# Attention in one fused kernel: reciprocal denominators and key norms travel as one turned row, and the work within a step is reordered

## The chip, the cores and the metric

One Trainium2 chip, one core, a hand-written kernel of 82,882 instructions. The metric is the device time of one execution in microseconds. The kernel before takes 3782.97 us (median of three runs, 3777.54 to 3786.43). Engines: TensorE (PE, with its weight loads as PEld), VectorE (DVE), ScalarE (ACT), GpSimd (POOL) and SyncE (SP), which here only issues DMAs.

## The reference

One layer: layer norm, cross attention of 32 x 64 queries over a context of 1601 rows, a gated recurrence, and a mixture of experts. Only the attention stage matters here. With `B` = 32 batches, 16 query heads, 4 key/value heads, head size 128 (all products in float32):

```python
q = rms_norm((x_normed @ Wq).reshape(B, 64, 16, 128), q_norm_w)
k = rms_norm((ctx @ Wk).reshape(B, 1601, 4, 128), k_norm_w)      # norm over the 128 of a head
v = (ctx @ Wv).reshape(B, 1601, 4, 128)
scores = einsum('bqhd,bkhd->bhqk', q, repeat(k, 4)) / sqrt(128)
out = einsum('bhqk,bkhd->bqhd', softmax(scores), repeat(v, 4))
```

## The kernel before, in words

Four stages follow one another: queries, attention, recurrence, experts. The attention stage (`attention_stage`, L354 to L1027) lasts from about 177 to 3100 us. Its work is cut into steps, one for each batch `b` and key/value head `h` (0 to 3); the four query heads of a key/value head form 256 query rows, two tiles `q` of 128. A step is a software pipeline over three heads at once: it computes the scores of head `h`, adds up probabilities times values of head `h - 1`, and projects keys of head `h + 2` and values of the next pair of heads. Each step has seven slots `j` = 0 to 6, and every engine has its own written-out order of operations within a slot; semaphores tie the engines together. All is float32: an operand is split into a high and a low part (`_hi`, `_lo`), and three products of parts are added.

What the slots hold, by engine:

- TensorE (L1007 on): in slot `j` it turns a slot of probabilities (`turn_probs`, L989: two tiles of 128 keys; slot `j + 1` of head `h - 1`, and in `j` = 6 slot 0 of head `h`), computes a piece of scores (`score_piece`, L975; a piece is 416 keys, pieces `c` = 0 to 3), projects a piece of keys (`project_keys`, L934, in the slots of `KEY_AT`), adds values (`add_values`, L1006), projects values (`project_values`, L953, two tiles of keys in the slots of `VALUE_AT`; four slots in even steps, three in odd ones, the last of these a single short tile), and in `j` = 0 sums the squares of the keys across partitions (`fold_sums`, L963). The keys have one PSUM bank, `kT_ps`.
- ScalarE: copies turned probabilities out of PSUM (`pT`, L769), the exponentials (L731, two halves for each `q`, slots of `EXPS`), copies keys (`kT_raw`, L742), values (`v_hi`, L753), the high part of the next batch's context (`c_hi`, L720) and of the queries (L726).
- VectorE: `pT` low part (L882), scaling of scores by the key norms while they leave PSUM (`scale_scores`, L867, reads `krb`), the cast `kT_hi` (L798), `v_lo` (L831), the sums of squares by blocks of 32 (L805), `k_ms` (L815), the denominators and their reciprocal (L838, L843), and in `j` = 6 `output` (L852), which frees the bank `o_ps` for the next step's first `add_values`.
- GpSimd: squares of the keys (L672), `kT_lo` (L679), `c_lo` (L658), `q_lo` (L664), and the power -0.5 of the key norms (`inverse_norms`, L686).
- SyncE: everything that goes through memory. Denominators and key norms have one number for each column, while the operations need them along the free axis in all partitions. So both are stored to a scratch tensor and come back broadcast to 128 partitions: `rden` by one DMA with a column for each query tile (L599) and one broadcast of 128 KB (L614), the norms turned by VectorE (`turn_norms`, L822), stored by four DMAs (L606) and broadcast in two halves of 416 KB (L625). SyncE also loads the context of the next batch (L571, 1602 KB, in step `h` = 0) and its queries (L577, step 1), and stores the output (L631). Its waits are served in the order in which they stand.

The context of the next batch is split in step `h` = 1, one quarter in each slot that also projects keys:

```python
KEY_AT = {1: 0, 3: 1, 4: 2, 5: 3}
...
if project and j in KEY_AT and next_context(b, h):
    split_context(b + 1, KEY_AT[j])
```

The order in TensorE's slot, cut to what matters:

```python
if values:
    add_values(b, h, j)
if project and j in VALUE_AT[h % 2]:
    project_values(b, h, VALUE_AT[h % 2][j])
```

## Time and profile before

| | |
|---|---|
| median of three runs | 3782.97 us (3777.54 to 3786.43) |
| profiled execution, device time | 3789.14 us |
| its span, first to last instruction | 3787.3 us |
| mean granted TensorE clock | 0.950 |
| PE busy | 3295.6 us (87%) |
| DVE busy | 2475.3 us (65%) |
| POOL busy | 1996.8 us (53%) |
| ACT busy | 1879.6 us (50%) |
| DMA | 314.25 MB, mean 83 GB/s |

The busy time of an engine is the union of its instructions. A matmul's end is modelled, so TensorE at "busy" may still be at half its clock; the granted clock is listed beside it. In the list of waits, an idle stretch is put down to the operation whose semaphore came last. Idle time of an engine that is not the bottleneck costs nothing.

### The profile page before, as it was taken

The page shows a single profiled execution, that of the slowest core. Times are in us where ns is not written, and L with a number is a line of the kernel's source. Part 1 is how long each engine was busy: PE and PEld are TensorE (multiplying, and loading weights), DVE is VectorE, ACT ScalarE, POOL GpSimd, SP SyncE. Part 2 cuts the span into 40 slices and gives each one's busy share as a digit, 9 for nine tenths or more (in the row PEclk, how much of TensorE's full clock was granted, in tenths as well). Part 3 has the DMA queues.
Part 4 walks back from the last instruction along what each step waited for, and adds up shares of the span by engine and source line. Part 5 has one row for each costly group of instructions (what it writes and reads, how often), then busy time and mean ns, then how long its engine had stood idle before and what let it go on. Part 6 is the DMA issues. An engine that isn't in the chain of part 4 may idle for free. (4 is left out here: it accounts for less than half of the span.)

```text
span 3787.3 us, 82882 instructions
## 1 busy us (share of the span) xinstructions
PE 3295.6 (87%) x22408; PEld 3122.3 (82%) x22408; DVE 2475.3 (65%) x6787; ACT 1879.6 (50%) x3584; POOL 1996.8 (53%) x1719
## 2 busy tenths in 40 slices
PE   7689999999999999999999999999999976774364
PEld 5489999999999999999999999999999975763253
DVE  6567777777777777777777777777777753554022
ACT  5445555555555555555555555555555542221132
POOL 1365555555555555555555555555555512354686
PEclk9899999999999999999999999999999987986687
DMA  3322222222222222222222222222222117330487
GB/s 122 136 66 72 70 71 80 86 73 70 75 76 77 71 70 70 71 80 72 70 70 70 70 74 78 70 70 70 72 81 87 53 42 172 68 67 12 115 203 193
DMA packets 299051, 314.25 MB, mean 83 GB/s; under 512 B 132976, under 2 KB 250608, under 8 KB 298736
## 3 DMA queue, kind: packets, MB, share of 16 engines
q1 hardware_dynamic: 282608, 296.64, 26.3%
q0 software_dynamic: 16384, 16.89, 2.5%
q8 instruction: 29, 0.48, 0.1%
q14 instruction: 30, 0.25, 0.0%
HBM read 261.43 MB, written 52.04 MB: 83 GB/s over the span
## 5 line engine op out<-in xcount | busy, mean ns | idle before, releaser
L672 POOL TENSOR_TENSOR attn_k_sq<-attn_kT_raw 128x416 f32<-128x416 f32 (+1 forms) x512 | 483.8, 945 | 780.0 <-ACT attn_kT_raw L742 543.9
L1006 PE MATMUL attn_o_ps<-attn_pT,attn_v_hi 128*128 128x256 f32 (+1 forms) x3328 | 648.2, 286 | 91.4 <-DVE attn_oT L852 89.5
L769 ACT ACTIVATE attn_pT<-attn_pT 128x512 fp32r<-128x512 f32 (+1 forms) x896 | 504.7, 563 | 402.2 <-PE attn_pT L989 392.9
L1006 PEld LDWEIGHTS attn_o_ps<-attn_pT,attn_v_hi 128*128 128x128 f32 (+1 forms) x3328 | 556.7, 190 | 115.8 <-DVE attn_pT L882 84.3
L867 DVE CUSTOM_DVE_ANT_0 attn_probs<-attn_s,attn_krb 128x416 f32<-128x416 f32 (+1 forms) x1024 | 577.4, 564 | 69.2 <-PE attn_s L975 55.3
L882 DVE TENSOR_TENSOR attn_pT<-attn_pT 128x512 fp32r<-128x512 f32 (+1 forms) x896 | 570.5, 637 | 70.4 <-ACT attn_pT L769 62.5
L731 ACT ACTIVATE attn_probs<-attn_probs,attn_shift,attn_rqb 128x801 f32<-128x801 f32 (+1 forms) x512 | 540.1, 1055 | 150.0 <-DVE attn_shift L908 137.8
L686 POOL TENSOR_TENSOR attn_k_r<-attn_k_ms,attn_neg_half 128x13 f32<-128x13 f32 x128 | 310.8, 2428 | 502.5 <-DVE attn_k_ms L815 502.5
L753 ACT ACTIVATE attn_v_hi<-attn_v 128x512 fp32r<-128x512 f32 (+1 forms) x448 | 253.8, 566 | 583.8 <-PE attn_v L953 574.5
L831 DVE TENSOR_TENSOR attn_v_lo<-attn_v,attn_v_hi 128x512 fp32r<-128x512 f32 (+1 forms) x448 | 292.1, 652 | 376.9 <-ACT attn_v_hi L753 375.6
L989 PE MATMUL attn_pT<-attn_ident,attn_probs 128*128 128x128 f32 (+1 forms) x3328 | 512.3, 273 | 0.0
L679 POOL TENSOR_TENSOR attn_kT_lo<-attn_kT_raw,attn_kT_hi 128x416 fp32r<-128x416 f32 (+1 forms) x512 | 497.3, 971 | 0.3 <-DVE attn_kT_hi L798 0.3
L1006 PE MATMUL attn_o_ps<-attn_pT,attn_v_lo 128*128 128x256 f32 (+1 forms) x1664 | 467.3, 281 | 0.0
L989 PEld LDWEIGHTS attn_pT<-attn_ident,attn_probs 128*128 128x128 f32 (+1 forms) x3328 | 408.8, 141 | 19.3
L975 PE MATMUL attn_s<-attn_kT_hi,attn_q_hi 128*128 128x416 f32 (+1 forms) x1024 | 410.1, 400 | 1.2 <-DVE attn_piece_max L867 1.2
L798 DVE CAST attn_kT_hi<-attn_kT_raw 128x416 fp32r<-128x416 f32 (+1 forms) x512 | 252.3, 493 | 233.4 <-ACT attn_kT_raw L742 223.9
L953 PE MATMUL attn_v<-attn_wv_hi,attn_c_hi 128*128 128x256 f32 (+1 forms) x1664 | 336.8, 284 | 26.2 <-POOL attn_c_lo L658 26.2
L975 PE MATMUL attn_s<-attn_kT_lo,attn_q_hi 128*128 128x416 f32 (+1 forms) x1024 | 356.1, 348 | 0.0
L975 PE MATMUL attn_s<-attn_kT_hi,attn_q_lo 128*128 128x416 f32 (+1 forms) x1024 | 355.3, 347 | 0.0
L953 PE MATMUL attn_v<-attn_wv_hi,attn_c_lo 128*128 128x256 f32 (+1 forms) x1664 | 336.4, 284 | 0.0
L953 PE MATMUL attn_v<-attn_wv_lo,attn_c_hi 128*128 128x256 f32 (+1 forms) x1664 | 335.8, 284 | 0.0
L742 ACT ACTIVATE attn_kT_raw<-attn_kT_ps 128x416 f32<-128x416 f32 (+1 forms) x512 | 251.3, 491 | 157.8 <-PE attn_kT_ps L934 153.9
(199 smaller groups left out, 6549.5 us busy)
## 6 DMA issues: line engine op xcount, KB each, us to landing
attn_krb<-scratch_krow SPq DMA_DIRECT2D x256, 416.0 KB, 5.3
attn_c_raw<-ctxT SPq DMA_DIRECT2D x32, 1602.0 KB, 6.6
scratch_qT<-query_qw SPq DMA_DIRECT2D x16, 1024.0 KB, 4.4
attn_q_raw<-scratch_qT SPq DMA_DIRECT2D x32, 512.0 KB, 3.3
attn_rden_b<-scratch_rden SPq DMA_DIRECT2D x128, 128.0 KB, 5.0
scratch_oT<-attn_oT SPq DMA_DIRECT2D x128, 128.0 KB, 1.7
rec_oT<-scratch_oT SPq DMA_DIRECT2D x32, 512.0 KB, 7.1
scratch_krow<-attn_k_rT SPq DMA_DIRECT2D x512, 1.6 KB
```

The costliest lines, as they stand in the source:

```text
L672: pool.tensor_tensor(k_sq[:, g % 2, 0:z - a], kT_raw[:, g % 2, 0:z - a], kT_raw[:, g % 2, 0:z - a], ALU.mult).then_inc(k_squared, 1)
L679: pool.tensor_tensor(kT_lo[:, h % 2, a:z], kT_raw[:, g % 2, 0:z - a], kT_hi[:, h % 2, a:z], ALU.subtract).then_inc(kT_lo_ready, 1)
L686: pool.tensor_tensor(k_r[:, 0:NT], k_ms[:], neg_half[:], ALU.pow).then_inc(k_r_ready, 1)
L731: act.activation(probs[:, h % 2, q, a:z], probs[:, h % 2, q, a:z], ACT.Exp, bias=shift[:, q:q + 1], scale=rqb[:, h * QT + q:h * QT + q + 1 ...
L769: act.activation(pT[:rows, bank, 0:n, 0], pT_ps[bank][:rows, 0:n], ACT.Copy).then_inc(pT_hi_ready, 1)
L831: dve.tensor_tensor(v_lo[:rows, pair % 2, sl], v_bank(h, i)[:rows, 0:n], v_hi[:rows, pair % 2, sl], ALU.subtract).then_inc(v_lo_ready, 1)
L867: dve.tensor_tensor_reduce(out=probs[:, h % 2, q, a:z], in0=s_bank(n)[:, 0:z - a], in1=krb[:, a:z], scale=1.0, scalar=LOWEST, op0=ALU.mult ...
L882: dve.tensor_tensor(pT[:rows, bank, 0:n, 1], pT_ps[bank][:rows, 0:n], pT[:rows, bank, 0:n, 0], ALU.subtract).then_inc(pT_lo_ready, 1)
L953: last = pe.matmul(bank[:z - a, k], cs[:, c, a:z], w[:, c, heads], start=n == 0, stop=n == 3 * C - 1)
L975: last = pe.matmul(s_bank(n)[:, 0:z - a], x[:, h, q * P:(q + 1) * P], y[:, h % 2, a:z], start=i == 0, stop=i == 2)
L989: last = pe.transpose(pT_ps[bank][:n, i, q * P:(q + 1) * P], probs[:, par, q, a:a + n], ident[:])
L1006: last = pe.matmul(o_ps[:], v[:n, hh // 2, t, head], pT[:n, bank, i, low], start=t == 0 and n3 == 0, stop=t == NT - 1 and n3 == 2)
```

## The change

1. The reciprocals of the denominators (2 columns) and the inverse key norms (13 columns) stand side by side in one tile `factors`. One turn by VectorE at the end of slot `j` = 1 (`turn_factors`), four stores, and two broadcasts into one tile `row_b`: the first carries the denominators and half of the norms (256 + 832 columns), the second the other half. `output` and `scale_scores` read their parts of `row_b` and wait for `row_ready`. The separate store and broadcast of the denominators go.
2. The squares of the keys go from GpSimd to ScalarE, which takes them from PSUM with `Square`; so the next `project_keys` also waits for `k_squared`.
3. Key piece 1 is projected in slot 2, not 3; the block sums go to slots 3, 4, 5, 6 of the same step, where the last stood in slot 0 of the next.
4. Exponentials: the third in slot 6, not 5; the fourth in slot 0 of the next step, not 6; all stand behind keys and values in ScalarE's slot.
5. The context split goes to steps and slots (1, 2), (1, 6), (2, 1), (2, 2). The context load is issued by ScalarE in step 0, slot 3 (and at the stage's start ahead of all), the query load by SyncE at the end of step 0.
6. TensorE projects values ahead of adding values in slot 0. VectorE takes the batch's query norms (`rqb`) in slot 2 and the denominators in slot 1.

The diff, cut:

```diff
-    EXPS = {3: (0, 0), 4: (1, 0), 5: (0, 1), 6: (1, 1)}
-    NE = len(EXPS)
+    EXPS = {3: (0, 0), 4: (1, 0), 6: (0, 1)}
+    LATE_EXP = (1, 1)
+    NE = len(EXPS) + 1
...
-    KEY_AT = {1: 0, 3: 1, 4: 2, 5: 3}
+    KEY_AT = {1: 0, 2: 1, 4: 2, 5: 3}
...
-    SUM_AT = {3: 0, 5: 1, 6: 2}
+    SUM_AT = {3: 0, 4: 1, 5: 2, 6: 3}
+    SPLIT_AT = {(1, 2): 0, (1, 6): 1, (2, 1): 2, (2, 2): 3}
+    NQ = QT
+    ROW = (NQ + NT) * P
+    FIRST = NQ * P + 2 * PIECE
...
+    rden, k_r = factors[:, 0:NQ], factors[:, NQ:NQ + NT]
+    rden_b, krb = row_b[:, 0:NQ * P], row_b[:, NQ * P:ROW]
... SyncE
-                if scores and not (isinstance(b, int) and b == B - 1):
-                    if h == 0:
-                        load_context(b + 1)
-                    if h == 1:
-                        load_queries(b + 1)
-                if values:
-                    sp.wait_ge(rden_ready, at(b, h, -1, 1, 1))
...
-                        sp.dma_start(d["rden"][bass.ds(bb * KH + hh, 1)].rearrange("u q p -> p (u q)"),
-                                     rden[:, hh % 2]).then_inc(rden_stored, 16)
-                if norm:
-                    sp.wait_ge(k_r_turned, at(b, h, 1, 1, 1))
+                if values or norm:
+                    sp.wait_ge(turned_factors, at(b, h, 1, 1, 1))
                     waits_here(sp, passed)
                     for r in range(Q32):
+                        sp.dma_start(d["rows"][bass.ds(b * KH + (h + 1), 1), :, r, :].rearrange("u t e -> (u t) e"),
+                                     factors_T[r * 32:r * 32 + NQ + NT]).then_inc(row_stored, 16)
+                    sp.wait_ge(row_stored, at(b, h, 1, 16 * Q32, 16 * Q32))
...
+                    wait_from(sp, o_ready, at(b, h, -1, 1, 0))
...
+                    if norm:
+                        wait_from(sp, s_copied, at(b, h, 0, NSC, SCORED[1]))
...
+                    sp.dma_start(row_b[:, first], row[:, first].broadcast_to([P, first.stop])
+                                 ).then_inc(row_ready[0], 16)
                 if norm:
+                    wait_from(sp, s_copied, at(b, h, 0, NSC, SCORED[3]))
...
+                    sp.dma_start(row_b[:, FIRST:ROW], row[:, FIRST:ROW].broadcast_to([P, ROW - FIRST])
+                                 ).then_inc(row_ready[1], 16)
...
+                if scores and h == 0 and not (isinstance(b, int) and b == B - 1):
+                    load_queries(b + 1)
... GpSimd
-                        squares(b, h, KEY_AT[j])
                         split_keys(b, h, KEY_AT[j])
-                    if project and j in KEY_AT and next_context(b, h):
-                        split_context(b + 1, KEY_AT[j])
+                    if (h, j) in SPLIT_AT and next_context(b, h):
+                        split_context(b + 1, SPLIT_AT[h, j])
... ScalarE
+            load_context(0)
             act.wait_ge(w_loaded, 48)
...
-                wait_from(act, k_squared, at(b, h, 2, NC, g - 1))
                 wait_from(act, kT_lo_ready, at(b, h, 2, NC, g - 1))
                 act.activation(kT_raw[:, g % 2, 0:z - a], kT_ps[:, 0:z - a], ACT.Copy).then_inc(kT_raw_ready, 1)
+                wait_from(act, k_summed, at(b, h, 2, NC, g - 1))
+                act.activation(k_sq[:, g % 2, 0:z - a], kT_ps[:, 0:z - a], ACT.Square).then_inc(k_squared, 1)
...
+                    if scores and (h, j) == (0, 3) and not (isinstance(b, int) and b == B - 1):
+                        load_context(b + 1)
...
-                    if scores and j in EXPS:
-                        exponentials(b, h, *EXPS[j])
                     if project and j in KEY_AT:
                         keys(b, h, KEY_AT[j])
                     if project and j in VALUE_AT[h % 2]:
                         values_hi(b, h, VALUE_AT[h % 2][j])
+                    if values and j == 0:
+                        exponentials(b, h, -1, *LATE_EXP)
+                    if scores and j in EXPS:
+                        exponentials(b, h, 0, *EXPS[j])
... VectorE
+            def turn_factors(b, h, values, norm):
+                if values:
+                    dve.wait_ge(rden_ready, at(b, h, -1, 1, 1))
+                if norm:
+                    dve.wait_ge(k_r_ready, at(b, h, 1, 1, 1))
+                wait_from(dve, row_stored, at(b, h, 1, 16 * Q32, 0))
+                dve.transpose(factors_T[:], factors[:]).then_inc(turned_factors, 1)
...
-                dve.wait_ge(rden_b_ready[par], moved(b, h, -1))
+                dve.wait_ge(row_ready[0], at(b, h, 1, 16, 16))
...
-                dve.wait_ge(krb_ready[c // 2], at(b, h, 0, 16, 16))
+                dve.wait_ge(row_ready[c // 2], at(b, h, 0, 16, 16))
...
-                    if norm and j == 0:
-                        sum_squares(b, h, 1, NC - 1)
...
-                    if norm and j == 2:
-                        turn_norms(b, h)
...
+                    if values and j == 1:
+                        denominators(b, h)
+                    if (values or norm) and j == 1:
+                        turn_factors(b, h, values, norm)
...
-                    if values and j == 0:
-                        denominators(b, h)
... TensorE
                 wait_from(pe, kT_raw_ready, at(b, h, 2, NC, g))
+                wait_from(pe, k_squared, at(b, h, 2, NC, g))
...
-                    if values:
-                        add_values(b, h, j)
-                    if project and j in VALUE_AT[h % 2]:
-                        project_values(b, h, VALUE_AT[h % 2][j])
+                    if j == 0:
+                        if project:
+                            project_values(b, h, VALUE_AT[h % 2][j])
+                        if values:
+                            add_values(b, h, j)
+                    else:
+                        if values:
+                            add_values(b, h, j)
+                        if project and j in VALUE_AT[h % 2]:
+                            project_values(b, h, VALUE_AT[h % 2][j])
```

## Rows read from the trace of the kernel before

**Rows 1.** Busy time by stretch, the stage's sum: PE, PEld, DVE, ACT, POOL.
```profile
sum 2900.00, PE 2759.98 PEld 2680.91 DVE 2113.88 ACT 1621.43 POOL 1585.68; mean PE 460.00 PEld 446.82 DVE 352.31 ACT 270.24 POOL 264.28
```

**Rows 2.** Waits, 1000 to 2800 us: total us, times, longest us.
```profile
PE attn_o_ps L1006 <- DVE attn_oT L852: 55.1, 40, 2.8
...
PE attn_s L963 <- DVE attn_k_part L805: 22.1, 49, 0.5
...
PE attn_kT_ps L934 <- ACT attn_kT_raw L742: 3.5, 3, 2.5
```

**Rows 3.** Timeline of PE: start, duration, operation, [idle before it, releaser].
```profile
1502.10 0.42 PE L963 MATMUL attn_s<-attn_k_part,attn_fold 128*128 128x52 f32 x2 [0.50 <-DVE attn_k_part L805]
1523.14 0.48 PE L1006 MATMUL attn_o_ps<-attn_pT,attn_v_hi 128*128 128x256 f32 x2 [2.82 <-DVE attn_oT L852]
...
1568.20 0.50 PE L1006 MATMUL attn_o_ps<-attn_pT,attn_v_hi 128*128 128x256 f32 x2 [0.39 <-DVE attn_oT L852]
...
1614.67 0.47 PE L1006 MATMUL attn_o_ps<-attn_pT,attn_v_hi 128*128 128x256 f32 x2 [2.17 <-DVE attn_oT L852]
```

**Rows 4.** Timelines of DVE and POOL around the end of a step 1.
```profile
1506.29 0.37 DVE L798 CAST attn_kT_hi<-attn_kT_raw 128x416 fp32r<-128x416 f32 x1
...
1519.40 2.17 DVE L798 CAST attn_kT_hi<-attn_kT_raw 128x354 fp32r<-128x354 f32 x1 [0.91 <-ACT attn_kT_raw L742]
...
1522.59 0.40 DVE L852 TENSOR_TENSOR attn_oT<-attn_o_ps,attn_rden_b 128x256 f32<-128x256 f32 x1
...
1504.82 2.43 POOL L686 TENSOR_TENSOR attn_k_r<-attn_k_ms,attn_neg_half 128x13 f32<-128x13 f32 x1 [4.58 <-DVE attn_k_ms L815]
...
1519.41 1.96 POOL L658 TENSOR_TENSOR attn_c_lo<-attn_c_raw,attn_c_hi 128x832 fp32r<-128x832 f32 x1
```

**Rows 5.** Windows: busy (instructions), then granted clock, DMA share, GB/s.
```profile
1517.50:1540.00 22.50, 19.68 (x131) 19.07 (x131) 16.50 (x45) 10.89 (x22) 13.71 (x13) 0.92 0.14 48
1607.50:1630.00 22.50, 19.84 (x142) 19.10 (x141) 16.99 (x47) 12.94 (x26) 15.25 (x13) 1.00 0.15 50
...
1525.50:1527.00 1.50, 1.50 (x7) 1.48 (x7) 0.20 (x1) 0.60 (x1) 0.63 (x1) 0.50 0.00 0
```

**Rows 6.** Timeline of PE, the first of six pairs of a projection of values.
```profile
1500.03 0.40 PE L953 MATMUL attn_v<-attn_wv_hi,attn_c_hi 128*128 128x256 f32 x2
```

**Rows 7.** Groups by line: busy us, mean ns of one | idle before.
```profile
L672 POOL TENSOR_TENSOR attn_k_sq<-attn_kT_raw 128x416 f32<-128x416 f32 (+1 forms) x512 | 483.8, 945 | 780.0 <-ACT attn_kT_raw L742 543.9
...
L731 ACT ACTIVATE attn_probs<-attn_probs,attn_shift,attn_rqb 128x801 f32<-128x801 f32 (+1 forms) x512 | 540.1, 1055 | 150.0 <-DVE attn_shift L908 137.8
...
L742 ACT ACTIVATE attn_kT_raw<-attn_kT_ps 128x416 f32<-128x416 f32 (+1 forms) x512 | 251.3, 491 | 157.8 <-PE attn_kT_ps L934 153.9
...
L278 ACT ACTIVATE query_sq<-query_qp 128x512 f32<-128x512 f32 x64 | 38.2, 598 | 47.8 <-PE query_qp L334 47.6
...
L267 ACT ACT_TABLE_LOAD x1 | 1.3, 1283 | 0.8 <-PEq L1917 0.8
```

**Rows 8.** Timelines of ACT, DVE and PE in slots 4 to 6 of an even step.
```profile
1541.91 0.60 ACT L753 ACTIVATE attn_v_hi<-attn_v 128x512 fp32r<-128x512 f32 x1 [0.74 <-PE attn_v L953]
1542.40 0.37 ACT L769 ACTIVATE attn_pT<-attn_pT 65x256 fp32r<-65x256 f32 x1
...
1543.15 0.41 DVE L882 TENSOR_TENSOR attn_pT<-attn_pT 65x256 fp32r<-65x256 f32 x1
...
1543.98 0.48 PE L1006 MATMUL attn_o_ps<-attn_pT,attn_v_hi 65*128 65x256 f32 x2
```

**Rows 9.** Timeline of SyncE's queue: the stores of the key norms.
```profile
1511.42 1.86 SPq L606 DMA_DIRECT2D scratch_krow<-attn_k_rT  x4
```

**Rows 10.** The tile krb, 1450 to 1700 us: landing of its 22 broadcasts.
```profile
DMA to landing us min/median/max: 3.9/5.5/6.6
```

**Rows 11.** The tile c_raw, 1450 to 1700 us: landing of its 3 loads.
```profile
DMA to landing us min/median/max: 6.3/6.4/11.4
```

**Rows 12.** Timeline of ACT at the stage's start: the first context split.
```profile
186.51 3.16 ACT L720 ACTIVATE attn_c_hi<-attn_c_raw 128x832 fp32r<-128x832 f32 x4 [1.95 <-DMA attn_c_raw<-ctxT]
```

101 lines of the change are left out of this document (37 added, 64 removed).

## The prediction

> **What bounds the kernel now.** I read the page first, then the busy time by stretch, then TensorE's waits in a steady stretch, then the timelines around each wait. The page gives TensorE as by far the busiest engine. The steady part of the attention stage runs from 200 to 3100 us, and there TensorE is busy 2759.98 of 2900 us while VectorE is at 2113.88, ScalarE at 1621.43 and GpSimd at 1585.68 [rows 1]. So this stage is a TensorE stream with holes: 140 us of holes is the most that any reordering can close, plus what the holes do to the clock. The program's matrix work isn't changed, so everything else (some 880 us of other stages) stays.
>
> The pattern of holes repeats every four steps (one batch), and a batch takes 90 us: windows of 22.5 us repeat with a period of four. In 1800 us, 20 batches, TensorE's own waits are 55.1 us for the output product (L852), 22.1 us for the sum of squares (L805) and 3.5 us for kT_raw [rows 2]: 80.7/20 = 4.04 us a batch. The timeline places them [rows 3]: 0.50 us before the fold L963 in odd steps (twice a batch), 0.39 us before the first add_values of step h = 0, and 2.82 or 2.17 us before the first add_values of step h = 2.
>
> The long one has a visible cause [rows 4]. The cast L798 of 354 columns takes 2.17 us at 1519.40 and ends at 1521.57; GpSimd's c_lo L658 runs 1519.41 to 1521.37. The same cast takes 0.37 us at 1506.29. Behind it on VectorE stand a sum of squares, a pT_lo and the output L852, which starts at 1522.59; TensorE resumes at 1523.14. So a split of the next batch's context, put into slot j = 5 of step 1, holds up a cast by 1.8 us just ahead of the one product that TensorE needs. The Trainium skill says the same in "SBUF — State Buffer", "Who interferes with whom": the two engines share a port pair, and the later one waits for the whole instruction.
>
> The clock is the second cost. It is 1.00, falls to 0.50 (1.2 of 2.4 GHz) after the 2.82 us hole, and the 22.5 us around it average 0.92; after the 2.17 us hole it stays at 1.00 [rows 5]. 0.08 x 22.5 = 1.8 us lost. Of ten batches between 1000 and 1900 us seven show 0.92: 1.26 us a batch.
>
> **The change, part by part.** I write T for the start of a step (its first turn on TensorE) and place events by walking each engine's new order by hand with the durations of the rows. TensorE in j = 0: turn 0.36, scores 0.65, projected values 1.4, added values 0.7, fold 0.25, scores 0.65, so T + 4.0; then turn, scores, keys 1.13, added values, scores, so T + 7.4 at the end of j = 1, T + 12.1 of j = 2. Odd steps come to 20.2 us, even ones to 22.3.
>
> *Order of TensorE in j = 0* (values projected before values are added). Two tiles of projection, 12 matmuls, take 1.4 us (six pairs 0.23 us apart from 1500.03 on [rows 6]). They move in front of the wait for the output. So 1.4 us of that wait is covered: all of the 0.39, and 2.17 to 2.82 becomes 0.8 to 1.4.
>
> *Context splits move* to (h 1, j 2), (1, 6), (2, 1), (2, 2). Beside the splits of (1, 2), (1, 6) and (2, 2) no cast follows for some 4 us. So the 1.8 us block ahead of the output goes, and with the reorder the whole h = 2 wait goes. The (2, 1) split starts behind the pow (2.43 us) and split_keys (0.97 at the mean), about T + 9.4 to 11.4; key piece 1 now comes in j = 2, so its cast wants to start at T + 10.3 and is blocked for 1.05 us. Next on VectorE is values_lo, which must wait for projected values until T + 12.4 anyway: cost nothing; if that cover weren't there, 1.05 us a batch. ScalarE's c_hi (0.87 us) now stands in (1, 6) ahead of the first pT copy of step 2, which makes the first scale_scores there end at T + 4.45 where TensorE wants the bank at T + 4.35: 0.2 us a batch.
>
> *Sum of squares of piece 3* goes from j = 0 of the next step to j = 6. VectorE would do it at T + 1.4 to 2.0 (after values_lo), the fold is at T + 3.1: both 0.50 us waits go.
>
> *Squares move from GpSimd (945 ns, x512) to ScalarE*, as Square straight from PSUM. The trace doesn't show that shape; the query stage's Square of 512 columns takes 598 ns, the copy of 416 columns 491 [rows 7]. Bounds 491 and 598; I take 0.49, the same columns. That is 4 x 0.49 = 1.96 us more on ScalarE a step, busy before 1621.43/2900 = 56% of the time (12.6 us a step), so 65%. A table change isn't due: ahead of attention there is one ACT_TABLE_LOAD, at L267, and the query stage's Square and attention's Exp both run behind it [rows 7]. What is new is a wait: project_keys of the next piece waits for k_squared, so the PSUM bank is free 0.49 us later. Between pieces 2 and 3 in an odd step TensorE leaves about 1.6 us; ScalarE needs 0.2 + 0.42 + 0.45, and Square 2 also waits for sum 0 on VectorE, which ends about 0.5 us before piece 3 wants to start. The keys now stand ahead of the exponential in ScalarE's order, so this holds. Cost nothing; without that cover 0.5 us a step. GpSimd loses 3.8 us a step; nothing on the path waits for it.
>
> *Exponentials.* The third goes from j = 5 to 6, the fourth to j = 0 of the next step, and all stand behind keys and values. That matters in j = 4. In an even step TensorE ends values slot 2 at 1541.7 and turns slot 6 at once; before, ScalarE did v_hi at 1541.91 and the pT copy at 1542.40, with the exponential already done [rows 8]. Now it is v_hi, exponential (1.05), pT copy (0.35), then VectorE's pT_lo (0.41): 0.2 + 0.5 + 1.05 + 0.35 + 0.41 + some 0.2 of hand-overs = 2.7 us behind 1541.7. TensorE wants it at 1543.98, 2.3 us behind [rows 8]. A new wait of 0.45 us in each even step. In odd steps slot 6 is one tile, v_hi is 0.28 long, and I get 0.2. The late exponential at T + 3.3 to 4.4 is wanted by the turn at T + 7.4, and by the denominators at T + 8.2: hidden.
>
> *Factors in one row.* Denominators and norms are turned once, at the end of j = 1. VectorE gets there at T + 8.6; the pow ends at T + 8.45 (k_ms T + 5.95, plus 2.43), so the new wait for it is about nothing; behind it stand pT_lo and the scores of j = 2, with 1 us to spare. The Trainium skill speaks against this place (same page and section): a VectorE tensor_tensor with both inputs in SBUF, as the denominators' add is, waits for a GpSimd operation that reads SBUF. By it the add would end with the pow and the turn come 0.35 us later. The trace disagrees for the pow: the 0.37 us cast at 1506.29 ran inside the pow of 1504.82 to 1507.25 [rows 4]. Either way the sum is unchanged.
> SP then issues four stores (1.86 us), waits for them and sends one broadcast of 256 + 832 columns. Before, the stores went at 1511.42, T + 13.1 [rows 9]; now at T + 9.1. I let them land by T + 13.3, and take for the broadcast the landing of the 416 KB pieces, 5.5 us in the middle, 6.6 at most [rows 10]: T + 18.8 to 19.9. The output comes at T + 21.4 in an odd step. Hidden by 1.5 us, and the output itself has 1 us to spare by the reorder. Two DMAs and one wait a step go away; nobody waited for them, so no gain.
>
> *Context load* moves to ScalarE's queue at (0, 3), beside that broadcast's last part. Its landing was 6.4 us in the middle and 11.4 at most [rows 11]; step 0 is an even one, a projection (1.4 us) longer, so a broadcast slowed to 8 us is still in time. Needed at (1, 2): hidden. At the stage's start it goes out ahead of the weights: up to 1.9 us (ScalarE waited 1.95 for it [rows 12]), I take 1.5.
>
> **The sum.** Waits per batch 4.04 before; after, 2 x 0.45 + 2 x 0.2 + 0.2 = 1.5. Waits of this size left the clock at 1.00, so 1.26 comes back too. (4.04 - 1.5 + 1.26) x 31 batches of steady state = 118 us, plus 1.5: 120. The profiled execution took 3789.14 us for its span of 3787.3, 6 us above the median 3782.97; the sum of 120 is taken off each alike. Forecast 3663, chance 0.50.
>
> **The rivals.**
> 1. *No new waits* (ScalarE starts the exponential early enough). (4.04 + 1.26) x 31 + 1.5 = 166: 3617. For it: 0.45 and 0.2 are differences of sums with errors of that size. 0.12.
> 2. *The lock moves only.* The cast of (2, 1) blocks for 1.05 us and shows on TensorE: 31 x 1.05 = 33 us back, 3696. For it: VectorE has the tightest chain there. Against: values_lo waits anyway. 0.12.
> 3. *ScalarE's queue is the new bound.* New waits come to what the old ones were, 4.04 a batch, without the clock's fall: only 39 + 1.5 us gained, 3742. For it: at the seam from j = 6 to 0 stand two copies, v_hi, q_hi and two exponentials (some 5.3 us) in about 5.5 us. 0.13.
> 4. *Slower: Square lands on the path.* Each of the four Squares delays the kT bank or the pT copy behind it by its 0.49 us in full: 7.8 us of new waits a batch in place of 4.04 + 1.26, so +2.5 x 31 = 79: 3862. It turns to a loss once the new waits pass 5.3 us a batch, 1.3 us a step. Against: ScalarE is idle 44% of the stage [rows 1], and each Square but one falls where the walk leaves TensorE 0.2 us or more. 0.08.
> 5. *Slower: one broadcast for all comes too late.* Issued at T + 13.3, it stalls TensorE in odd steps once landing takes over 8.9 us; at 11.4 it is 2.5 us twice a batch and two falls of the clock, with 1.5 of the rest: 10.1 against 5.3, +149: 3930. 0.02.
> 6. *Even*: gains and new waits cancel, 3783. 0.03.
>
> **How the numbers follow.** This kernel's three runs lie 0.23% apart, so 0.2% (7.6 us) is what can be told. Forecast and rivals 1 to 3 are faster: 0.87. Even 0.03. Rivals 4 and 5: 0.10. The range goes from 3612 (rival 1) to 3750 (rival 3) and leaves out rivals 4 to 6, 0.13, and the tails.
>
> **What would show it.** Right: the TensorE waits on L852 and L805 gone, no window of the steady stretch under 1.00, a batch of about 86.2 us; small waits on pT_lo ahead of add_values in j = 6, longer in even steps; casts of 1.4 us or so in (2, 1) only. Wrong: TensorE waiting at project_keys for ScalarE's Square (rival 4), or VectorE idle at the output for a DMA (rival 5), or clock falls that stay although the 2.8 us hole is gone.

## The result, and the profile after

The changed kernel takes 3609.1 us (median of four runs, 3606.44 to 3612.89), the kernel before 3780.26 us: a ratio of 0.9535, interval 0.9512 to 0.9558. The forecast was 3663 with a range of 3612 to 3750. The direction was right and the gain, 171 us against a forecast of 120, lies just beyond the range's fast end. The profiled executions differ by about as much: 3789.14 us before, 3612.89 after, with spans of 3787.3 and 3611.1.

The page of the kernel after, its totals and the granted clock in 40 slices (the attention stage is roughly the fourth to the thirty-second digit):

```profile
PE 3256.1 (90%) x22408; PEld 3098.8 (86%) x22408; DVE 2475.9 (69%) x6789; ACT 2078.4 (58%) x4096; POOL 1541.1 (43%) x1207
...
PEclk9889999999999999999999999999999989886787
```

Busy time by stretch of the kernel after: the stretch, then PE, PEld, DVE, ACT and POOL busy, then granted clock, DMA share and GB/s. The first row answers [rows 1], the second the 22.5 us of [rows 5].

```profile
200.00:2930.00 2730.00, 2717.73 (x19577) 2656.38 (x19576) 2113.93 (x5959) 1816.54 (x3617) 1130.87 (x888) 1.00 0.23 77
...
1517.50:1540.00 22.50, 22.50 (x166) 22.14 (x165) 17.38 (x49) 16.38 (x33) 8.71 (x7) 1.00 0.22 73
...
400.00:2800.00 2400.00, 2394.99 (x17290) 2343.33 (x17289) 1862.48 (x5245) 1606.36 (x3201) 1001.47 (x786) 1.00 0.23 78
```

TensorE had 140 us of holes in 2900; now it has 12 in 2730. The list of waits names no wait of PE at all between 1000 and 2720 us, where [rows 2] had three. What is left shows on its weight loads (total us, times, longest):

```profile
PEld attn_o_ps L1001 <- DVE attn_pT L878: 12.4, 41, 0.3
PEld attn_pT L984 <- issue: 4.9, 20, 0.2
```

The best clock for a steady kernel is one of its own instructions that runs once a batch. Here it is a register move ahead of the context load. The first row is the kernel before, the second the kernel after (x30, then ns, then first and last start):

```profile
L571 SPq MOVE attn_c_raw<-ctxT x30: 29/29/33, 302.0 to 2928.6; - x30
```
```profile
L690 ACTq MOVE attn_c_raw<-ctxT x30: 29/29/38, 310.1 to 2790.2; - x30
```

A batch took (2928.6 - 302.0)/29 = 90.57 us and takes (2790.2 - 310.1)/29 = 85.52. That is 5.05 us a batch, 157 us for 31. The spans differ by 176, so some 19 us come from outside the steady batches. Most of them stand at the end of the attention stage. The last store of an output inside the loop over batches (x120) and the last output of all (x128), five steps later, mark the same work in both kernels (first and last start; before first, then after):

```profile
L631 SPq MOVE scratch_oT<-attn_oT x120: 29/29/29, 323.1 to 3019.3; - x120
L852 DVE TENSOR_TENSOR attn_oT<-attn_o_ps,attn_rden_b x128: 401/408/425, 256.7 to 3121.9; 128x256 f32<-128x256 f32 x128
```
```profile
L616 SPq MOVE scratch_oT<-attn_oT x120: 29/29/37, 320.5 to 2864.9; - x120
L848 DVE TENSOR_TENSOR attn_oT<-attn_o_ps,attn_row_b x128: 412/415/423, 256.3 to 2946.2; 128x256 f32<-128x256 f32 x128
```

From the one to the other it took 102.6 us and takes 81.3: 21.3 us less, where five steps at the steady rate would give 6.3. So 15 of the 19 us are the end's own. In that stretch the clock was 0.92 and is 1.00:

```profile
3019.30:3122.00 102.70, 82.57 (x542) 77.35 (x542) 58.44 (x170) 42.92 (x83) 23.80 (x22) 0.92 0.17 39
```
```profile
2864.90:2946.50 81.60, 75.66 (x539) 70.96 (x538) 58.55 (x171) 47.28 (x93) 16.47 (x13) 1.00 0.15 49
```

VectorE's waits for the denominators were 11.0 us and are 1.4 (before over 3010 to 3126 us, after over 2840 to 2950):

```profile
DVE attn_oT L852 <- DMA attn_rden_b<-scratch_rden: 11.0, 3, 5.6
```
```profile
DVE attn_oT L848 <- DMA attn_row_b<-scratch_rows: 1.4, 1, 1.4
```

### The profile page after: what moved, and what is told of

Read it like the earlier page. It is cut to its first block and busy times, and to the rows that moved or that the text cites. A ratio compares the mean times of both kernels' runs of the same rounds, so it can differ in the third digit from the quotient of the medians.

```text
span 3611.1 us, 81938 instructions
## 1 busy us (share of the span) xinstructions
PE 3256.1 (90%) x22408; PEld 3098.8 (86%) x22408; DVE 2475.9 (69%) x6789; ACT 2078.4 (58%) x4096; POOL 1541.1 (43%) x1207
## 2 busy tenths in 40 slices
DMA packets 248379, 314.51 MB, mean 87 GB/s; under 512 B 98432, under 2 KB 199936, under 8 KB 248064
## 5 line engine op out<-in xcount | busy, mean ns | idle before, releaser
L863 DVE CUSTOM_DVE_ANT_0 attn_probs<-attn_s,attn_row_b 128x416 f32<-128x416 f32 (+1 forms) x1024 | 570.7, 567 | 56.7 <-PE attn_s L970 56.4
L1001 PEld LDWEIGHTS attn_o_ps<-attn_pT,attn_v_hi 128*128 128x128 f32 (+1 forms) x3328 | 548.8, 188 | 34.4 <-DVE attn_pT L878 25.0
L664 POOL TENSOR_TENSOR attn_factors<-attn_k_ms,attn_neg_half 128x13 f32<-128x13 f32 x128 | 310.7, 2428 | 346.9 <-DVE attn_k_ms L808 346.9
L984 PEld LDWEIGHTS attn_pT<-attn_ident,attn_probs 128*128 128x128 f32 (+1 forms) x3328 | 401.3, 140 | 28.5 <-issue 7.1
L948 PE MATMUL attn_v<-attn_wv_hi,attn_c_hi 128*128 128x256 f32 (+1 forms) x1664 | 332.3, 281 | 28.6 <-POOL attn_c_lo L645 28.6
L1001 PEld LDWEIGHTS attn_o_ps<-attn_pT,attn_v_lo 128*128 128x128 f32 (+1 forms) x1664 | 312.3, 188 | 0.0
L798 DVE TRANSPOSE_TENSOR_REDUCE attn_k_part<-attn_k_sq 128x13 f32<-128x416 f32 x512 | 308.3, 602 | 0.0
```

Of the source, the lines that this page charges most:

```text
L664: pool.tensor_tensor(k_r, k_ms[:], neg_half[:], ALU.pow).then_inc(k_r_ready, 1)
L798: dve.tensor_reduce(k_part[:, g * PB:(g + 1) * PB], k_sq[:, g % 2].rearrange("p (i e) -> p i e", e=32), AX_X, ALU.add, apply_transpose=Tru ...
L863: dve.tensor_tensor_reduce(out=probs[:, h % 2, q, a:z], in0=s_bank(n)[:, 0:z - a], in1=krb[:, a:z], scale=1.0, scalar=LOWEST, op0=ALU.mult ...
L948: last = pe.matmul(bank[:z - a, k], cs[:, c, a:z], w[:, c, heads], start=n == 0, stop=n == 3 * C - 1)
L984: last = pe.transpose(pT_ps[bank][:n, i, q * P:(q + 1) * P], probs[:, par, q, a:a + n], ident[:])
L1001: last = pe.matmul(o_ps[:], v[:n, hh // 2, t, head], pT[:n, bank, i, low], start=t == 0 and n3 == 0, stop=t == NT - 1 and n3 == 2)
```

## The experiments

The theory at the start was the prediction's: the context splits held up one cast, the order of TensorE's work covered part of the wait, and the sum of piece 3 removed the fold's wait, three separate effects that add. Ratios below are to the kernel before, timed on the same chip (its median was 3783.9, 3818.35, 3779.56 and 3793.54 us on the four chips used, so absolute times are compared within a chip only). "Before plus" and "after minus" say from which side an experiment starts. Of the letters in the expectations, A is this additive picture and C that the edits at the seam of two steps carry the gain and the rest is neutral; B and D stand for the rivals, that other parts (the row's path above all) carry it or some of it; F and G are for and against a cost of a column store to the transfers behind it.

### The parts one by one, from the kernel before

**Before plus the new places of the context splits** (b_split, ScalarE's and GpSimd's; GpSimd's lines are shown)

```diff
+    SPLIT_AT = {(1, 2): 0, (1, 6): 1, (2, 1): 2, (2, 2): 3}
-                    if project and j in KEY_AT and next_context(b, h):
-                        split_context(b + 1, KEY_AT[j])
+                    if (h, j) in SPLIT_AT and next_context(b, h):
+                        split_context(b + 1, SPLIT_AT[h, j])
```

> The kernel before with one edit: the context splits of ScalarE and GpSimd at steps and slots (1,2), (1,6), (2,1), (2,2). Theory A (the gain is TensorE's holes, each with its own cause): the 354-column cast at the end of step 1 falls from 2.17 to 0.35 us, the wait before the first add_values of step 2 from 2.2 to 2.8 us to 0.4 to 1.0, and the clock no longer falls (0.82 us a batch by 2 us windows of the trace before): (1.8 + 0.82) x 31 = 81 us off 3780, so 3700; fold waits and the 0.39 us wait stay. Theory B (the gain comes from the turned row, that is from an earlier broadcast): within 10 us of 3780, VectorE idle before the output for the denominators' broadcast.

Measured: 3740.03 us, ratio 0.9874 (0.9850 to 0.9897). The 2.82 us hole is gone and the clock stays at 1.00, but only 44 us came. The clock alone accounts for some 25 of them (0.82 us a batch, worked out below); the order or the sum alone left its falls in place.

**Before plus the new order in TensorE's slot 0** (b_order)

```diff
-                    if values:
-                        add_values(b, h, j)
-                    if project and j in VALUE_AT[h % 2]:
-                        project_values(b, h, VALUE_AT[h % 2][j])
+                    if j == 0:
+                        if project:
+                            project_values(b, h, VALUE_AT[h % 2][j])
+                        if values:
+                            add_values(b, h, j)
```

> The kernel before with one edit: in slot 0 TensorE projects values ahead of adding values. Theory A: 1.4 us of projection covers the 0.39 us wait of step 0 and 1.4 of the 2.2 to 2.8 us of step 2; what remains is too short for the clock to fall: (0.39 + 0.16 + 1.4 + 0.82) x 31 = 86 us off, 3694. Theory B: within 10 us of 3780, the wait only moves behind the projection since the output itself is late.

Measured: 3791.56 us, ratio 1.0011 (0.9996 to 1.0026): nothing. The timeline of PE in this kernel shows why. The wait for the output has fallen from 2.82 to 1.44 us, and the fold right behind it waits 1.19 us where it waited 0.50 at most:

```profile
1524.21 0.47 PE L1006 MATMUL attn_o_ps<-attn_pT,attn_v_hi 128*128 128x256 f32 x2 [1.44 <-DVE attn_oT L852]
1526.33 0.66 PE L963 MATMUL attn_s<-attn_k_part,attn_fold 128*128 128x52 f32 x2 [1.19 <-DVE attn_k_part L805]
```

VectorE does both: the output at the end of slot 6, the sum of squares of piece 3 in slot 0 behind it. TensorE's projection had covered the first, and so arrived at the second earlier.

**Both** (b_both: the two diffs above together)

> The kernel before with both edits, splits moved and order of slot 0. Theory A: no output wait is left and no clock fall: (0.55 + 2.65 + 0.82) x 31 = 125 us off, 3655; the two fold waits of 0.5 us a batch stay and are all that is left. If the two edits cover the same wait, the sum of their single gains (81 + 86) is not reached; that is what A says too. Theory B: the row, the squares and the exponentials carry more than half of the 171 us, so this one is above 3695.

Measured: 3740.93 us, ratio 0.9878 (0.9855 to 0.9901), the same as the splits alone. No wait for the output is left, and the fold now waits 1.65 us once:

```profile
1506.51 0.42 PE L965 MATMUL attn_s<-attn_k_part,attn_fold 128*128 128x52 f32 x2 [1.65 <-DVE attn_k_part L807]
1529.34 0.42 PE L965 MATMUL attn_s<-attn_k_part,attn_fold 128*128 128x52 f32 x2 [0.50 <-DVE attn_k_part L807]
```

**Before plus the sum of piece 3 in slot 6** (b_sum)

```diff
-                    if norm and j == 0:
-                        sum_squares(b, h, 1, NC - 1)
+                    if project and j == NS - 1:
+                        sum_squares(b, h, 2, NC - 1)
```

> The kernel before with one edit: the block sum of piece 3 in slot 6 of its own step, behind the output. Theory C: only the fold waits of the odd steps go (0.66 us each, twice a batch: 41 us), the output waits and the clock falls stay: 3740. Rival: single edits at the seam bring nothing at all without the split's move, as the order alone: 3780.

Measured: 3729.22 us, ratio 0.9832 (0.9813 to 0.9852), 64 us. The fold waits no more; the wait for the output stays (up to 2.9 us, 38 times between 1000 and 2720 us).

**All three** (b_both_sum: the three diffs together; again as b_both_sum_2, on another chip)

> The kernel before with three edits: splits moved, order of slot 0, and the block sum of key piece 3 in slot 6 of its own step. Theory C (one serial chain of VectorE at the seam of two steps feeds both the output and, two operations later, the fold; TensorE pays for whichever comes last, so single edits only move the wait): with the sum gone from slot 0 nothing is left behind the output, the fold waits of 0.50, 0.78, 0.50 and 1.65 us a batch (each some 0.16 longer than its modelled idle) go: 4 us x 31 = 120 off 3741, 3620 to 3640. Rival D (ScalarE's order and the squares carry the rest): VectorE now waits in slot 6 for GpSimd's square, pT_lo of slot 1 comes late, and the time stays above 3700.

> The kernel before with splits moved, order of slot 0 and the block sum of piece 3 in slot 6, a second time, beside the whole change. Theory C (these three close all holes; the turned row, the squares on ScalarE and the late exponential bring nothing more): within 0.3% of the changed kernel. Rival D: the changed kernel is faster by 0.5% or more.

Measured: 3622.63 us, ratio 0.9494 (0.9476 to 0.9512), and the second time 3596.85, ratio 0.9516 (0.9487 to 0.9546). There the whole change took 3610.89 (below). So three small edits bring as much as the whole change, and on that chip 14 us more. Alone they brought 44, -8 and 64 us, which is 100 (each against before on its chip), together 196 and 183: the holes lie in series on one VectorE chain, and each edit alone lets TensorE run into the next link. So the additive picture fell, and theory C took its place.

Their gain lies in the steady part. The end of the stage, from the loop's last store to the last output as above, still takes 96.2 us in b_both_sum_2 (2831.6 to 2927.8), where the changed kernel has 81.3.

Between the two chips this kernel differs by 26 us, while before differs by 39. In the slower run's trace TensorE waited 15 times, up to 2.7 us, for the copy of the keys (1000 to 2720 us), in the other's twice. VectorE also waited for the denominators' broadcast, 13 times (17.9 us over the whole stage) in the slower run and 3 times (9.5 us) in the other. What caused these is not settled.

### The parts taken back, from the kernel after

**After minus the sum of piece 3 in slot 6** (a_sum_back)

```diff
-    SUM_AT = {3: 0, 4: 1, 5: 2, 6: 3}
+    SUM_AT = {3: 0, 4: 1, 5: 2}
+                    if norm and j == 0:
+                        sum_squares(b, h, 1, NC - 1)
```

> The changed kernel with one edit: the block sum of key piece 3 back in slot 0 of the next step. Theory C: fold waits return, and since values are projected first and VectorE reaches the sum only behind pT_lo and the first scaled scores (T + 4.0 to 4.6 against a fold at T + 3.1), by 0.8 to 1.5 us in each of four steps: +100 to +190 us, 3710 to 3800. Rival D: the squares are early now, the fold waits little: under 3650.

Measured: 3783.1 us, ratio 0.9911 (0.9894 to 0.9929). One instruction in another slot gives four fifths of the gain back. The fold waits in every step, the timeline of PE in two of them:

```profile
1510.65 0.42 PE L960 MATMUL attn_s<-attn_k_part,attn_fold 128*128 128x52 f32 x2 [1.22 <-DVE attn_k_part L798]
1532.55 0.42 PE L960 MATMUL attn_s<-attn_k_part,attn_fold 128*128 128x52 f32 x2 [1.47 <-DVE attn_k_part L798]
```

**After minus the new order in slot 0** (a_order_back: the order's diff reversed)

> The changed kernel with values added ahead of the projection in slot 0, as before. Theory C: the output ends at about T + 1.4 and pT_lo of slot 0 before it; add_values would start at T + 1.0, so 0.4 to 0.6 us of wait comes back in each step and nothing behind it: 0.5 x 4 x 31 = 62 us, 3673. Rival: the order brings nothing by itself, as on the kernel before: 3611.

Measured: 3639.61 us, ratio 0.9598 (0.9582 to 0.9614). Against the changed kernel's 0.9535 to 0.9554 that is some 20 us worse. The cover for the output is worth little once the output comes in time, but it isn't nothing: 0.3 us of wait for it came back once a batch (6.2 us in 20 times, 1000 to 2720 us), and the weight loads wait 24.6 us for pT_lo in place of 12.4. The expectation's two ends, 3673 and 3611, both missed.

**After with the squares back on GpSimd** (a_square_back)

```diff
-                act.activation(k_sq[:, g % 2, 0:z - a], kT_ps[:, 0:z - a], ACT.Square).then_inc(k_squared, 1)
+                pool.tensor_tensor(k_sq[:, g % 2, 0:z - a], kT_raw[:, g % 2, 0:z - a], kT_raw[:, g % 2, 0:z - a],
+                                   ALU.mult).then_inc(k_squared, 1)
```

> The changed kernel with the squares of the keys on GpSimd again (and TensorE no longer waiting for k_squared). Theory C: neither engine is on the path here; 3609 within 10 us. Rival D (the move to ScalarE is a main part of the gain, since GpSimd's square stands ahead of its kT_lo and behind VectorE's sums): VectorE waits at the sums for GpSimd and TensorE at the seam, 3640 or more. Rival E (Square costs on ScalarE): some 5 to 20 us faster than 3609.

Measured: 3614.95 us, ratio 0.9470 (0.9447 to 0.9492), on the chip where before took 3818.35. The move of 512 squares, some 256 us of ScalarE's time and 465 of GpSimd's, is worth nothing that shows in the trace: a batch takes 85.42 us against 85.52. By the ratio this kernel would be 0.7 to 0.9% ahead of the changed one (0.9535 and 0.9554). But the changed kernel wasn't timed on this chip, so a difference that small stays open.

### The row of factors

**After, with the denominators on a path of their own** (a_two_paths: a column stored, a broadcast of 128 KB, as before the change; the row then holds the norms alone)

```diff
-                dve.wait_ge(row_ready[0], at(b, h, 1, 16, 16))
+                dve.wait_ge(rden_b_ready[par], moved(b, h, -1))
...
+                        sp.dma_start(d["rden"][bass.ds(bb * KH + hh, 1)].rearrange("u q p -> p (u q)"),
+                                     rden2[:, hh % 2]).then_inc(rden_stored, 16)
...
+                    sp.dma_start(rdenb2[:, hh % 2], d["rden"][bass.ds(bb * KH + hh, 1)].rearrange(
+                        "u q p -> u (q p)").broadcast_to([P, ROWS])).then_inc(rden_b_ready[hh % 2], 16)
```

> The changed kernel with the denominators on a path of their own again: stored by one DMA with a column for each query tile, and broadcast by a DMA of 128 KB; only the norms go in the turned row. Theory C: the row takes away two DMAs a step that nobody waits for: 3609 within 8 us. Theory B (the row brings part of the gain): VectorE idle before the output for the denominators' broadcast, 20 us or more slower.

Measured: 3943.6 us, ratio 1.0342 (1.0319 to 1.0366), slower than before by 125 us. Theory C was wrong here. Waits of DVE and of SyncE's queue between 1000 and 2720 us:

```profile
DVE attn_oT L860 <- DMA attn_rdenb<-scratch_rden: 208.5, 70, 4.9
...
SPq L30 <- DMA scratch_rden<-attn_rden: 406.3, 59, 9.9
```

and SyncE's queue in one step, the column's store first, its broadcast 12.1 us behind it:

```profile
1516.82 0.41 SPq L595 DMA_DIRECT2D scratch_rden<-attn_rden  x1
1517.55 1.91 SPq L602 DMA_DIRECT2D scratch_rows<-attn_factors_T  x4
1528.92 0.14 SPq L609 DMA_DIRECT2D attn_rdenb<-scratch_rden  x1
```

In the kernel before the same store took some 8.6 us, but there it was issued 6 us ahead of the stores of the norms, so most of that passed before SyncE came to wait for it. In the step shown SyncE waits the last 0.7 us, from 1513.3 to 1514.0; between 1000 and 2720 us it waited 28 times in 76, 23.3 us in all. Its queue in that step of before:

```profile
1505.37 0.41 SPq L599 DMA_DIRECT2D scratch_rden<-attn_rden  x1
1511.42 1.86 SPq L606 DMA_DIRECT2D scratch_krow<-attn_k_rT  x4
1514.30 0.38 SPq L614 DMA_DIRECT2D attn_rden_b<-scratch_rden  x1
```

(The second of these three is the row of [rows 9].) In the kernel after, the denominators are ready later, because the last exponential is later; four stores of a row, 1.92 us to issue, and then the broadcast go out within 3.3 us:

```profile
1504.46 1.92 SPq L592 DMA_DIRECT2D scratch_rows<-attn_factors_T  x4
1507.77 0.38 SPq L604 DMA_DIRECT2D attn_row_b<-scratch_rows  x1
```

So in the steady part the row isn't a gain by itself: the three edits without it are as fast. It seems to be what makes the late exponential affordable; no run has the early exponential beside two paths in the changed kernel, so that is argued and not shown. At the end of the stage, with less work to hide behind, the row does show. From the loop's last store to the last output this kernel takes 111.7 us, the changed one 81.3; before and every kernel made from it, all with two paths, take 96 to 103.

**After, with an unneeded column store beside the row** (a_col: 256 numbers of 4 bytes to a scratch tensor, read by nobody; VectorE's reciprocal of the next step waits for the store, and the list shows no such wait)

```diff
+                        sp.dma_start(d["rden"][bass.ds(bb * KH + hh, 1)].rearrange("u q p -> p (u q)"),
+                                     rden).then_inc(col_stored, 16)
                     sp.wait_ge(row_stored, at(b, h, 1, 16 * Q32, 16 * Q32))
```

> The changed kernel with one DMA more a step: the column store of the 256 reciprocals (4 bytes each) to a scratch tensor nobody reads, issued by SyncE behind the four row stores; only the next step's reciprocal and the stage's end wait for it. Theory F (the column store itself loads the DMA engines, and the turned row's gain is to be rid of it): the broadcasts land at 5 us or later in place of 3.7, DMA share up from 0.23 to about 0.27; time 3611 to 3640, since the output has some 2 us to spare. Rival G (the two-path kernel was slow only since SyncE waited for the store's receipt): landings stay at 3.7 and the time at 3611.

Measured: 4141.57 us, ratio 1.0917 (1.0898 to 1.0935), over 500 us for one kilobyte a step. Part of it is the clock, 0.94 between 400 and 2800 us where the changed kernel has 1.00. VectorE and TensorE wait for the broadcasts behind it (400 to 2800 us), which land 10.5 us after issue in place of 3.6:

```profile
DVE attn_oT L855 <- DMA attn_row_b<-scratch_rows: 344.5, 81, 8.2
...
PE attn_o_ps L1008 <- DVE attn_oT L855: 224.0, 73, 5.9
...
attn_row_b<-scratch_rows SPq DMA_DIRECT2D x128, 416.0 KB, 10.5
```

The DMA view of 1503 to 1522 us in 40 slices of 0.475 us. The column is issued at 1504.95 and the first broadcast at 1506.08; from the eleventh slice to the twenty-ninth the rates stay under 50 GB/s, and 385 comes only in the thirty-first, at 1517:

```profile
GB/s 0 4 4 4 4 0 2 0 82 64 0 0 0 0 0 46 27 9 27 18 18 9 9 9 18 9 18 9 18 73 385 297 388 371 161 0 0 274 2 0
```

So what is issued right behind the column moves at a crawl until about 12 us after the column's issue, the same time as from the store to its broadcast in a_two_paths. What holds it up in between, the trace doesn't show.

**After, with the denominators and the turn one slot later** (a_turn_late)

```diff
-                    if values and j == 1:
+                    if values and j == 2:
                         denominators(b, h)
-                    if (values or norm) and j == 1:
+                    if (values or norm) and j == 2:
                         turn_factors(b, h, values, norm)
```

> The changed kernel with the denominators and the turn of the factors in slot 2, not 1, so the row path starts some 3.5 us later (4.5 in odd steps). Stores at T + 12.6, broadcast issued at T + 15.9, landed at T + 19.6 by the median landing of 3.7 us; the output of an odd step is due at T + 21.4. Theory C with that slack: 3611 within 10 us. Rival B (the row path is close to the path): VectorE idle before the output for the row, TensorE behind it, 20 us or more slower.

Measured: 3698.95 us, ratio 0.9752 (0.9734 to 0.9769), about 80 us given back. The list of waits between 1000 and 2720 us has the cause, and beside it a wait for the Square that the prediction's fourth rival was about:

```profile
DVE attn_oT L848 <- DMA attn_row_b<-scratch_rows: 56.8, 67, 2.4
...
PE attn_kT_ps L929 <- ACT attn_k_sq L731: 11.3, 19, 0.6
```

A slot is about 3.5 us, and VectorE is late by 56.8/67 = 0.85 us in nearly every step: by this estimate the row has some 2.7 us to spare in the changed kernel.

### The exponential, and a better kernel

**After, with the exponential of slot 4 ahead of values_hi** (a_exp_first; again as a_exp_first_2)

```diff
+                    if scores and j == 4:
+                        exponentials(b, h, 0, *EXPS[j])
                     if project and j in VALUE_AT[h % 2]:
                         values_hi(b, h, VALUE_AT[h % 2][j])
...
-                    if scores and j in EXPS:
+                    if scores and j in EXPS and j != 4:
                         exponentials(b, h, 0, *EXPS[j])
```

> The changed kernel with one edit: in slot 4 ScalarE does the exponential between keys and values_hi, not behind both. Theory A: ScalarE idles 1.03 us there for the projected values and the shift is ready, so pT slot 6 and its low part come 0.5 us earlier and the 0.34 us late start of add_values in slot 6 of even steps goes: twice 0.34 x 31 = 21 us, 3588. Rival: values_hi then comes late, values_lo with it, and the wait moves to VectorE's pT_lo of slot 6: 3609 or a few us more.

> The changed kernel with the exponential of slot 4 ahead of values_hi, a second time, beside the whole change: 8 us faster (3601.9 stood against 3609.1 of another call); if that was the chip, no difference.

Measured: 3601.87 us, ratio 0.9511 (0.9489 to 0.9534), and 3600.15, ratio 0.9526 (0.9497 to 0.9555). Beside the changed kernel on the same chip it is 10.7 us faster.

**The changed kernel again** (after_again)

> The changed kernel itself, to stand beside the three others on one chip. Expected 0.9535 of before, as the first timing gave.

Measured: 3610.89 us (3610.08 to 3611.7), ratio 0.9554 (0.9525 to 0.9583). It is the reference for the comparisons on that chip.

**The exponential first, and the sum of piece 1 behind pT_lo in slot 5** (a_best)

```diff
-    SUM_AT = {3: 0, 4: 1, 5: 2, 6: 3}
+    SUM_AT = {3: 0, 5: 2, 6: 3}
+                    if project and j == 5:
+                        sum_squares(b, h, 2, 1)
                     if values and j == NS - 1:
                         output(b, h)
```

> The same, and the block sum of piece 1 moved behind pT_lo in slot 5 of VectorE. The low part of pT slot 6 then starts 0.5 us earlier on VectorE (it stands at 0.2 us late twice a batch now): 0.2 x 2 x 31 = 12 us below a_exp_first. Rival: Square of piece 3 on ScalarE waits for that sum and holds up the pT copy of slot 0 behind it: no gain or a loss of up to 10 us.

Measured: 3584.53 us (3581.64 to 3585.57), ratio 0.9483 (0.9454 to 0.9512): 26 us, 0.7%, below the changed kernel and faster than every other one. Its windows show that TensorE has hardly more to win from the order of the work (PE busy 2398.45 of 2400 us). PEld is idle for 32 us in 28.4 batches, 1.13 us a batch, of which 8.4 us in 29 times is still a wait for VectorE; the three edits on before reach the same 1.13:

```profile
400.00:2800.00 2400.00, 2398.45 (x17491) 2367.97 (x17490) 1871.35 (x5308) 1643.18 (x3241) 1015.17 (x796) 1.00 0.23 79
```

## Why the prediction was right or wrong

**What bounds the kernel: right.** TensorE's holes and what they did to the clock make up the steady gain. The other stages stayed (the part behind the attention stage is 662 us in both profiled executions).

**The size of the holes: wrong, too small.** This is the step that failed most. The prediction took 4.04 us a batch from PE's idle time [rows 2]. That undercounts, since a matmul's end is modelled. A fold usually starts 0.12 us behind the instruction ahead of it, and with the wait it starts 0.78 us behind: 0.66 lost where the row says 0.50, and so 0.16 at each wait. With 92 waits in 20 batches [rows 2] that is 0.7 us a batch. A further wait of each batch is in no row of PE, the fold's in step 0. The weight loads list it (1000 to 2800 us), 0.38 us a batch:

```profile
PEld attn_s L963 <- DVE attn_k_part L805: 7.6, 20, 0.6
```

The weight loads are the better measure. In the kernel before PEld is busy 2229.95 of the 2400 us, in 26.5 batches:

```profile
400.00:2800.00 2400.00, 2292.45 (x16326) 2229.95 (x16325) 1758.26 (x4956) 1355.65 (x2600) 1327.39 (x1169) 0.99 0.24 73
```

That is 6.42 us idle a batch, and 56.67/28.1 = 2.02 after. The kernel with the fewest holes has 1.13 (a_best), of which 0.3 is still a wait. Taking 1.13 for none, the holes were 5.3 us and 0.9 are left (with 0.8 for none, 5.6 and 1.2): 4.4 us a batch closed, where the prediction had 4.04 - 1.5 = 2.54. This is most of the miss: of the 1.86 us between the two, some 1.3 is the undercounted size of the old holes and 0.6 the new waits. That the batch was taken as 90 us and not 90.57 hardly matters.

**The new waits: the place right, the size too large.** Forecast was 0.45 us in each even step, 0.2 in each odd one and 0.2 for c_hi. Measured are 0.30 us twice a batch for pT_lo (41 times in 20 batches, as many as there are even steps) and 0.24 once, put down to issue. In an even step the walk comes out close. These are the timelines of ACT, DVE and PE in slot 4 to 6 of the kernel after, as in [rows 8]:

```profile
1513.46 0.60 ACT L742 ACTIVATE attn_v_hi<-attn_v 128x512 fp32r<-128x512 f32 x1 [1.03 <-PE attn_v L948]
1513.96 1.05 ACT L718 ACTIVATE attn_probs<-attn_probs,attn_shift,attn_rqb 128x801 f32<-128x801 f32 x1
1515.00 0.37 ACT L760 ACTIVATE attn_pT<-attn_pT 65x256 fp32r<-65x256 f32 x1
...
1515.40 0.42 DVE L878 TENSOR_TENSOR attn_pT<-attn_pT 65x256 fp32r<-65x256 f32 x1
...
1515.87 0.51 PE L1001 MATMUL attn_o_ps<-attn_pT,attn_v_hi 65*128 65x256 f32 x2
```

TensorE is done with the values when its next turn starts, at 1513.27, and adds values at 1515.87, 2.60 us later, against 2.7 forecast. TensorE wanted it about 0.3 us sooner. For the odd steps' 0.2 and the 0.2 of c_hi nothing like it is listed. The experiment fits: with the exponential first, 10.7 us came, 0.34 a batch.

**The clock: right in kind, the frequency too high.** It stays at 1.00 in the whole steady part. But the 1.26 us a batch was worked out from ten batches, of which seven fell. Summed over 400 to 2830 us of the kernel before in stretches of 2 us, the clock cost 22.2 us in 26.8 batches, 0.82 a batch. With it the steady sum closes: 4.4 + 0.82 = 5.2 us a batch against 5.05 measured from the loads. The forecast's was 2.54 + 1.26 = 3.8. So of the 56 us by which the spans' difference of 176 passes the forecast of 120, 39 are steady ones.

**The end of the stage: left out.** The prediction multiplied by 31 batches and gave the stage's end nothing of its own. Five last steps became 15 us shorter beyond the steady rate, out of the 19 us outside the 31 batches. Two things changed there: VectorE waits 9.6 us less for the denominators' broadcast, and the clock is 1.00 where it was 0.92. The three edits alone don't bring this, the kernels with the row and no column store all have it (81 to 88 us, the others 96 and more); how much is the row's and how much the clock's isn't separated. So "two DMAs and one wait a step go away; nobody waited for them, so no gain" holds in the steady part and not at the end.

**The start: not realised.** The context load goes out earlier, but TensorE's wait for the first c_lo is 28.6 us where it was 26.2, so the 1.5 us did not come. The context now goes first, and the two weight matrices land 5.8 and 8.6 us after their issue where they took 3.8 and 4.6.

**The three edits as separate prices: wrong, though the sum hid it.** The splits were priced at 1.8 us ahead of one product, with the whole h = 2 wait going by splits and order together, and the fold's waits by the sum. The expectations for single edits carried that on: 3700 for the splits and 3694 for the order, 84 and 90 us under that chip's 3783.9, where 44 and nothing came. The cast, pT_lo, output and sum of piece 3 form one chain on VectorE across the seam of two steps. Removing a link at its front moves the wait to the fold at its back. Only with the sum gone from slot 0 do the other two count: 183 us at least, together, against 100 alone.

**Squares to ScalarE: right, at nothing.** The Square of 416 columns takes 0.52 us, where 0.49 was taken and 598 ns was the upper bound [rows 7]. ScalarE is busy 1606.36/2400 = 67%, forecast 65. No table load came. No wait at project_keys shows, but a_turn_late has it at once (0.6 us): the cover is as thin as the prediction's 0.5 us a step said.

**The lock: right where it was priced at nothing.** The casts of the keys, one of which took 2.17 us [rows 4], take 358 ns in the middle and 1480 at most, the latter in the step with the (2, 1) split, and TensorE doesn't wait. The Trainium skill's "SBUF — State Buffer", "Who interferes with whom", lets a VectorE tensor_tensor with two SBUF inputs wait for a GpSimd operation that reads SBUF; the prediction weighed that rule at the pow. The rows below are the denominators' add in two steps, and GpSimd around the first of them:

```profile
1526.01 0.86 DVE L834 TENSOR_TENSOR attn_den<-attn_den_parts 128x2 f32<-128x2 f32 x1
...
1503.51 0.15 DVE L834 TENSOR_TENSOR attn_den<-attn_den_parts 128x2 f32<-128x2 f32 x1
...
1525.94 0.92 POOL L657 TENSOR_TENSOR attn_kT_lo<-attn_kT_raw,attn_kT_hi 128x416 fp32r<-128x416 f32 x1
...
1523.55 2.43 POOL L664 TENSOR_TENSOR attn_factors<-attn_k_ms,attn_neg_half 128x13 f32<-128x13 f32 x1 [2.84 <-DVE attn_k_ms L808]
```

The add of 0.15 us takes 0.86 and ends at 1526.87, with kT_lo at 1526.86: the trace agrees for kT_lo. For the pow it doesn't, as the prediction said from before: the add at 1503.51 ran in 0.15 us inside the pow of that step (1501.27 to 1503.70). What the prediction missed is that kT_lo would be the one to hold it. It cost the path nothing, since the row has 2.7 us to spare.

**The row's slack: right in sign, the landing wrong.** 1.5 us were forecast with a landing of 5.5 us [rows 10]. The broadcasts land 3.8 and 3.6 us after issue, now that three of them no longer go out together, which adds 1.7: 3.2, where the estimate from a_turn_late is 2.7. The context load, now in ScalarE's queue, has 7.5 us to landing in place of 6.4 [rows 11] and hides. Rival 5, one broadcast too late, did not come, but a column store beside it or one slot's delay brings its sign at once, VectorE idle at the output for a DMA.

```profile
attn_row_b<-scratch_rows SPq DMA_DIRECT2D x128, 544.0 KB, 3.8
attn_row_b<-scratch_rows SPq DMA_DIRECT2D x128, 416.0 KB, 3.6
attn_c_raw<-ctxT ACTq DMA_DIRECT2D x32, 1602.0 KB, 7.5
```

The nearest of the rivals was the first (3617, no new waits): its mechanism is not what happened, since small waits did come, but its number was closer than the forecast's because the holes had been counted too small. The range's fast end stood on this rival, with the undercount in it, and so had no room for more.

## What to carry to other kernels

Measure the holes of TensorE by its weight loads or by the time between recurring instructions, not by the idle time of its matmuls, and subtract what a kernel without waits shows. Waits that one other engine's chain releases are not to be added up or removed one by one: find the chain's last link in front of TensorE, since that one's edit decides what the others are worth (here one sum of squares, 64 us alone and four fifths of the whole when taken back). Move an engine's long operation behind the short ones that the busiest engine waits for, and keep columns of single numbers off a DMA queue that something needs within 12 us. Price the end of a pipeline by itself, since a wait that is hidden in the steady part can show there.

## What the runs showed of the hardware

- A store of 256 numbers, one column to each query tile, is slow to land though it moves 1 KB: some 8.6 us in a step of the kernel before, and 12.1 us from its issue to the broadcast that waits for it in a_two_paths. The transfers right behind it in a_col move at most at 46 GB/s from 2.8 to about 12 us after its issue, then at 297 to 388. The four stores of the turned row (1.9 KB each) land 1.3 us after their issue in the middle. The Trainium skill, "DMA: Bandwidth & Descriptors", "Rules for kernel authors", says that a non-contiguous last dimension becomes one descriptor per element. The packets agree: the changed kernel has 98432 under 512 bytes, a_col 133248, which is 272 more in each of 128 steps for 256 numbers and little else.
- The same store with nothing but four short stores behind it, as in the kernel before, cost VectorE nothing between 1000 and 2720 us, since its result was wanted some 9 us later. At the end of the stage VectorE waited 11.0 us for its broadcast. Its price is one of latency and of what stands behind it.
- The pow of GpSimd (2.43 us) doesn't keep VectorE's two-input add or its cast from running, while kT_lo held up the add and c_lo the cast until their own ends. No run here tells why.
